# Input weights of gathered experts split by halves of their columns, with one low part in four made by GpSimd

### What is the reference?

```python
def _L3_ffn_ref(hidden_states, router_gate, gate_w, up_w, down_w):
    ...
    xe = x[tok_idx]
    h = jax.nn.silu(jnp.einsum('ech,ehi->eci', xe, gate_w)) * jnp.einsum('ech,ehi->eci', xe, up_w)
    ye = jnp.einsum('eci,eih->ech', h, down_w) * top_g[..., None]
    out = jnp.zeros_like(x).at[tok_idx.reshape(-1)].add(ye.reshape(-1, H))
    return out.reshape(B, S, H)
...
    x = x + _L0_ffn_ref(_layernorm(x, axis=-1), L0_ffn_gate_w, L0_ffn_w1, L0_ffn_w2)
    ...
    x = x + _L2_ffn_ref(_layernorm(x, axis=-1), L2_ffn_gate_w, L2_ffn_gate_b, L2_ffn_W1, L2_ffn_b1, L2_ffn_W2, L2_ffn_b2)
    ...
    x = x + _L3_ffn_ref(_layernorm(x, axis=-1), L3_ffn_router_gate, L3_ffn_gate_w, L3_ffn_up_w, L3_ffn_down_w)
    return x
```

### What was edited?

A half of an input weight is now a half of its columns (all 256 rows, 512 of the 1024 hidden columns), where it was a half of its rows. So the load takes two pieces of 2 KB for each partition where it took one of 4 KB, and the hidden products of the first half of the columns wait only for the first half's splits. Quarter 3 of each input weight's low part is made by GpSimd, in the queue between its gathers and its scatters. The order of the splits is new: in VectorE's quarters the input weights' low parts come ahead of h's low part, the output weights' (in layers 0 and 2) come last and a quarter later, and where the next step is full the tokens' low part comes in the last quarter before that quarter's other work (in layer 3 after the gating product). ScalarE makes the output weights' high parts later too. TensorE waits for the output weights by halves.

```diff
--- before.py
+++ after.py
@@ -1228,13 +1228,17 @@
             def quarters2(next_is_half):
                 if not lead:
                     return (0, 1, 2, 3), (), (), ()
-                return ((0, 1), (2, 3), (), ()) if next_is_half else ((0,), (1,), (2,), (3,))
+                return ((0, 1), (2, 3), (), ()) if next_is_half else ((), (0,), (1,), (2, 3))
 
             def x_after(next_is_half):
                 return 1 if next_is_half else 3
 
             def quarters(next_is_half):
                 return ((0, 1), (2, 3), (), ()) if next_is_half else ((0,), (1,), (2, 3), ())
+
+            def quarter(q):
+                at = q % 2 * F + q // 2 * (F // 2)
+                return slice(at, at + F // 2)
 
             turned_banks = (1, 3) if swiglu else (2, 3)
             half = [(NT + 1 - u) // 2 for u in range(2)]
@@ -1251,7 +1255,7 @@
             s_b2 = [signal(f"moe_b2_in{u}", 16 * half[u]) for u in range(2)] if b2 is not None else None
             s_hi = [signal(f"moe_w_high{m}", 4 * NT) for m in range(n_in)]
             s_hi2 = signal("moe_w2_high", 4 * NT)
-            s_split = [signal(f"moe_w_split{m}", 2 * NT, first=2) for m in range(n_in)]
+            s_split = [[signal(f"moe_w_split{m}_half{h}", (1 + h) * NT, first=1 + h) for h in range(2)] for m in range(n_in)]
             s_split2 = signal("moe_w2_split", 2 * NT, first=2)
             s_xT_ps = [signal(f"moe_xT_in_psum{u}", half[u]) for u in range(2)]
             s_xhi, s_xsplit = signal("moe_x_high", NT), signal("moe_x_split", NT)
@@ -1287,9 +1291,10 @@
 
                     for m in range(n_in):
 
-                        sp.wait_ge(*s_split[m](none_if_first(2 * s.t - 1 + h)))
-                        sp.dma_start(raw[m][:, h * F:(h + 1) * F],
-                                     w_ins[m][bass.ds(e, 1), h * P:(h + 1) * P, :].rearrange("a p f -> p (a f)"))\
+                        sp.wait_ge(*s_split[m][h](none_if_first((1 + h) * s.t)))
+                        sp.dma_start(raw[m].rearrange("p (c f) -> p c f", c=DC)[:, :, h * (F // 2):(h + 1) * (F // 2)],
+                                     w_ins[m][bass.ds(e, 1), :, h * (F // 2):(h + 1) * (F // 2)]
+                                     .rearrange("a (c p) f -> p (a c) f", p=P))\
                             .then_inc(s_raw[m][h].sem, 16)
 
                 def load_out(s, e, h):
@@ -1358,12 +1363,23 @@
                                              in_offset=bass.IndirectOffsetOnAxis(ap=ids_now[:, s.u, n:n + 1], axis=0))\
                             .then_inc(s_xin[s.u].sem, 16)
 
+                def low_last(s):
+                    part = quarter(3)
+                    for m in range(n_in):
+                        g.wait_ge(*s_hi[m](4 * s.t + 4))
+                        hi, lo = (z.rearrange("p c f -> p (c f)")[:, part] for z in in_parts[m][s.u])
+                        g.tensor_tensor(lo, raw[m][:, part], hi.bitcast(FP32), ALU.subtract).then_inc(s_split[m][1].sem, 1)
+
                 for k in range(3):
                     gather(Step(0, k))
+                for k in range(2):
+                    low_last(Step(0, k))
 
                 def step(s):
                     if s.at(3).exists():
                         gather(s.at(3))
+                    if s.at(2).exists():
+                        low_last(s.at(2))
                     g.wait_ge(*s_stored[s.u](16 * s.moved))
                     g.wait_ge(*s_y[s.u](s.it + 1))
                     g.tensor_copy(rows_now[:, s.u, 0:s.width], pair_rows[:, bass.ds(s.block, s.width)]).then_inc(s_rows.sem, 1)
@@ -1407,12 +1423,13 @@
                         t_eng.wait_ge(*(s_act, s_gated)[m](s.events + p - 1))
 
                 def hidden(s):
-                    for m in range(n_in):
-                        t_eng.wait_ge(*s_split[m](2 * s.t + 2))
                     t_eng.wait_ge(*s_xsplit(s.t + 1))
                     x_now = [x_cols(s, z) for z in range(2)]
                     for p in range(s.n):
                         for m in range(n_in):
+                            if p % (s.n // 2) == 0:
+                                h = p // (s.n // 2)
+                                t_eng.wait_ge(*s_split[m][h]((1 + h) * (s.t + 1)))
                             o = bank(p if n_in == 1 else 2 * m + p % 2)
                             hidden_bank_free(s, m, p)
                             if s.half:
@@ -1442,7 +1459,6 @@
                         ins.then_inc(s_turned.sem, 1)
 
                 def output(s):
-                    t_eng.wait_ge(*s_split2(2 * s.t + 2))
                     t_eng.wait_ge(*s_y[s.u](s.it))
                     left = [h_half(s.u, z) if s.half else h_part[s.u][z] for z in range(2)]
                     per_event = FC // s.n
@@ -1451,6 +1467,8 @@
                         for f in range(FC):
                             if n == 0 and f % per_event == 0:
                                 t_eng.wait_ge(*s_hsplit(s.events + f // per_event + 1))
+                            if n == 0 and f % (FC // 2) == 0:
+                                t_eng.wait_ge(*s_split2(2 * s.t + 1 + f // (FC // 2)))
                             ins = product(o, ([z[:, f, n * P:(n + 1) * P] for z in left],
                                               [out_parts[s.u * lead][z][:, f, :] for z in range(2)]),
                                           f == 0, f == FC - 1)
@@ -1489,8 +1507,8 @@
                     if q == 0:
                         if not s.first(2):
                             a.wait_ge(*s_hps(s.at(-1).events))
-                    a.copy(in_parts[m][s.u][0].rearrange("p c f -> p (c f)")[:, q * 512:(q + 1) * 512],
-                           raw[m][:, q * 512:(q + 1) * 512]).then_inc(s_hi[m].sem, 1)
+                    a.copy(in_parts[m][s.u][0].rearrange("p c f -> p (c f)")[:, quarter(q)], raw[m][:, quarter(q)])\
+                        .then_inc(s_hi[m].sem, 1)
 
                 def high2(s, q):
                     if q % 2 == 0:
@@ -1551,8 +1569,6 @@
                             high_gated(s, q - 2)
                         if not s.half and q >= 1:
                             high_gated(s, q - 1)
-                        if not s.half and q == FPAIRS - 1:
-                            high_gated(s, q)
                     elif not s.half:
                         a.wait_ge(*s_hps(s.events + q + 1))
                         if not s.first() or q >= 2:
@@ -1582,13 +1598,15 @@
                     if k == 1:
                         for p in range(FPAIRS):
                             activate(Step(0, 0), p)
+                        if swiglu:
+                            high_gated(Step(0, 0), FPAIRS - 1)
                     high_x(Step(0, k))
 
                 def step(s):
                     for q in range(4):
-                        for q2 in quarters2(s.at(1).half)[q]:
-                            if s.at(lead).exists():
-                                high2(s.at(lead), q2)
+                        if not lead:
+                            for q2 in quarters2(s.at(1).half)[q]:
+                                high2(s, q2)
                         if s.at(1).exists():
                             activate(s.at(1), q)
                         for q1 in quarters(s.at(1).half)[q]:
@@ -1599,18 +1617,24 @@
                             evict(s.at(-1))
                         if q == x_after(s.at(1).half) and s.at(2).exists():
                             high_x(s.at(2))
+                        if swiglu and q == FPAIRS - 1 and s.at(1).exists() and not s.at(1).half:
+                            high_gated(s.at(1), q)
+                        if lead and s.at(1).exists():
+                            for q2 in quarters2(s.at(1).half)[q]:
+                                high2(s.at(1), q2)
 
                 steps(a, step)
                 evict(Step(0, NT - 1))
 
             def vector(v):
                 def low(m, s, q):
+                    if q == 3:
+                        return
                     v.wait_ge(*s_hi[m](4 * s.t + q + 1))
-                    part = slice(q * 512, (q + 1) * 512)
-                    hi, lo = (z.rearrange("p c f -> p (c f)")[:, part] for z in in_parts[m][s.u])
-                    ins = v.tensor_tensor(lo, raw[m][:, part], hi.bitcast(FP32), ALU.subtract)
-                    if q % 2 == 1:
-                        ins.then_inc(s_split[m].sem, 1)
+                    hi, lo = (z.rearrange("p c f -> p (c f)")[:, quarter(q)] for z in in_parts[m][s.u])
+                    ins = v.tensor_tensor(lo, raw[m][:, quarter(q)], hi.bitcast(FP32), ALU.subtract)
+                    if q >= 1:
+                        ins.then_inc(s_split[m][q // 2].sem, 1)
 
                 def low2(s, q):
                     v.wait_ge(*s_hi2(4 * s.t + q + 1))
@@ -1695,21 +1719,26 @@
                         if not lead:
                             for q2 in quarters2(s.at(1).half)[q]:
                                 low2(s, q2)
```

(17 more changed lines are left out.)

### What did one profiled run look like?

One profiled execution on the slowest core, in us unless ns is written; L12 is line 12 of the kernel. 1 busy time (PEld: TensorE's weight loads), 2 busy tenths in 40 slices (PEclk: granted clock), 3 DMA queues, 4 the chain that ended last, 5 costly groups with the idle time before them and its releaser, 6 DMA issues.

```text
span 2057.5 us, 33125 instructions
## 1 busy us (share of the span) xinstructions
PE 1603.7 (78%) x10588; PEld 1486.5 (72%) x10588; DVE 1444.0 (70%) x2914; ACT 878.0 (43%) x1701; POOL 505.0 (25%) x596
## 2 busy tenths in 40 slices
PE   3886399998488788885764988984797289999993
PEld 3776398988477777774564988884687189999993
DVE  4875777775787466666347777775875669898985
ACT  2441356664234222222213666651342157666761
POOL 2431134443142100000001333332432113323221
PEclk9996699999699689997756999997898589999997
DMA  2001376764300200000014766653001247666654
GB/s 72 1 0 42 121 232 206 236 207 140 101 0 1 77 21 0 0 0 0 1 41 144 228 213 206 210 186 106 11 0 42 97 167 242 212 222 211 249 193 141
DMA packets 152994, 235.66 MB, mean 115 GB/s; under 512 B 18280, under 2 KB 120828, under 8 KB 152892
## 3 DMA queue, kind: packets, MB, share of 16 engines
q1 hardware_dynamic: 141660, 203.74, 30.3%
q0 software_dynamic: 11232, 30.69, 4.5%
HBM read 210.66 MB, written 23.72 MB: 114 GB/s over the span
## 4 chain that ended last, share of the span: by engine, by line
PE 52%; DVE 22%; issue 13%; POOL 5%; DMA 4%; ACT 3%; SPq 1%; DVEq 0%; POOLq 0%; ACTq 0%
PE psum L1382 10%; PE psum L1384 10%; PE psum L1383 10%; PE psum L1822 3%; PE psum L1823 3%; PE psum L1824 3%; PE psum L901 3%; DVE w_parts L1611 3%; POOL probs L486 3%; DVE h_parts L1643 2%; DVE x L1750 2%; PE psum L562 2%; PE psum L2032 1%; DMA arena<-xn_scratch,ids_now 1%; PE psum L913 1%
## 5 line engine op out<-in xcount | busy, mean ns | idle before, releaser
L1382 PE MATMUL psum<-xT_parts,w_parts 128*128 128x256 f32 x1024 | 310.1, 303 | 70.7 <-DVE xT_parts L1625 50.7
L1383 PE MATMUL psum<-xT_parts,w_parts 128*128 128x256 f32 x1024 | 305.5, 298 | 0.0
L1384 PE MATMUL psum<-xT_parts,w_parts 128*128 128x256 f32 x1024 | 304.9, 298 | 0.0
L1382 PE MATMUL psum<-w_parts,h_parts 128*128 128x256 f32 x936 | 272.5, 291 | 3.3 <-DVE w_parts L1619 3.3
L1382 PEld LDWEIGHTS psum<-xT_parts,w_parts 128*128 128x128 f32 x1024 | 213.5, 209 | 77.2 <-issue 67.3
L1384 PE MATMUL psum<-w_parts,h_parts 128*128 128x256 f32 x936 | 265.3, 283 | 0.0
L1383 PE MATMUL psum<-w_parts,h_parts 128*128 128x256 f32 x936 | 265.2, 283 | 0.0
L1611 DVE TENSOR_TENSOR w_parts<-arena,w_parts 128x512 fp32r<-128x512 f32 x368 | 236.5, 683 | 32.8 <-ACT w_parts L1492 32.7
L1492 ACT CAST w_parts<-arena 128x512 fp32r<-128x512 f32 x368 | 210.4, 625 | 111.0 <-DMA arena<-in_L_ffn_gate_w 38.1
L1503 ACT CAST w_parts<-arena 128x512 fp32r<-128x512 f32 x276 | 163.0, 625 | 148.1 <-PE psum L1384 124.6
L1383 PEld LDWEIGHTS psum<-xT_parts,w_parts 128*128 128x128 f32 x1024 | 213.9, 209 | 0.0
(11 more groups left out here) (343 smaller groups left out, 3552.3 us busy)
## 6 DMA issues: line engine op xcount, KB each, us to landing
arena<-in_L_ffn_w SPq DMA_DIRECT2D x92, 512.0 KB, 4.9
arena<-in_L_ffn_W SPq DMA_DIRECT2D x92, 512.0 KB, 5.3
arena<-in_L_ffn_gate_w SPq DMA_DIRECT2D x46, 512.0 KB, 5.8
arena<-in_L_ffn_up_w SPq DMA_DIRECT2D x46, 512.0 KB, 5.3
arena<-in_L_ffn_down_w SPq DMA_DIRECT2D x46, 512.0 KB, 6.1
y_back<-ys_scratch SPq DMA_DIRECT2D x48, 256.0 KB, 3.7
xn_scratch<-arena SPq DMA_DIRECT2D x3, 2048.0 KB, 7.5
arena<-in_L_ffn_b SPq DMA_DIRECT2D x23, 128.0 KB, 4.3
```

Of the source, the lines that this page charges most:

```text
L1382: t_eng.matmul(o, ah, bh, start=first, stop=False)
L1383: t_eng.matmul(o, ah, bl, start=False, stop=False)
L1384: return t_eng.matmul(o, al, bh, start=False, stop=last)
```

### How fast was the old version?

| what | value |
|---|---|
| median of 3 runs | 2060.03 us (2051.13 to 2064.55) |
| the profiled execution's own time | 2059.23 us |
| its span in the profile | 2057.5 us |
| TensorE busy (matmul) | 1603.7 us, 78% |
| VectorE busy | 1444.0 us, 70% |
| ScalarE busy | 878.0 us, 43% |
| GpSimd busy | 505.0 us, 25% |
| mean granted TensorE clock | 0.867 of full speed |

### Faster or slower?

The edit cost 0.7% of the run time.

The changed kernel took 2077.21 us (median of 10 runs, 2072.63 to 2082.16) against 2061.22 us for the kernel before on the same chip: a ratio of 1.007 with a 95% interval of 1.0048 to 1.0092, so 16 us slower, where 35 us less had been forecast.

What follows compares the result with a forecast made beforehand. The prediction took TensorE to bound the three gathered layers, idle mainly waiting for VectorE's low part of the tokens. It summed 33 us of waits plus 6 of clock minus 4 of later loads to 35 us, giving 2025 us, range 1998 to 2052.

Steps and rivals of the forecast that it cites:

- What bounds the kernel: Three gathered expert layers: TensorE bound, busy 220 of 236, 231 of 258, 332 of 345 us; idle nearly all one wait.
- three quarters of the 44 us as gone, 33 us: Gathered layers: TensorE's waits for the tokens' low part from VectorE (15.3, 21.5, 7.3 us) shrink by 33 us.
- the sum: Whole kernel: 33 us of waits plus 6 us of clock minus 4 us of later loads, 35 us faster.
- Four operations of about 0.68 us are 2.7 us: VectorE, full next steps of the first two layers: four low parts leave the queue ahead of the tokens' part, 2.7 us.
- An estimated 0.95 us for each 128x512 part: GpSimd's low part of the input weights: estimated duration, from 1.9 us for 128x1024; counted against the change.
- 6 us for a clock that falls less after fewer gaps: TensorE's granted clock in the gathered layers: some 6 us gained because fewer gaps lower it less.
- The loads at the start of each layer are issued later: Start of each layer: loads go out 1 to 2 us later, a loss of 4 us in all.
- The way to be slower: Loads wait behind later output splits and GpSimd, ScalarE waits for raw weights, its activations hold TensorE's banks; ending near 2090 us.
- price of 69 us: Cost of the strongest way to be slower: 2 us in half of the 69 steps, against a gain of 39.
- The chance of 0.10: Whole kernel: chance given to being slower by over 1%.
- 0.22: Whole kernel: chance given to a time within 1% of the kernel before.

### Why was the prediction wrong?

The main cause of the measured outcome is the new place of the output weights' splits in the gelu and relu layers (0 and 2). The loads of the output weights wait for these splits, the loads of the input weights stand behind them in the sync engine's queue, and so input weights come late though their own buffer has long been free. The change made the kernel 16 us slower; with that place alone put back it took 2029.1 us, 48 us less, and with the two loads exchanged in the queue and all else of the change kept 2038.9 us, under the 2061.6 us of the kernel before in either case.

A second cause kept the forecast gain from coming: while GpSimd subtracts, VectorE's subtractions and casts from SBUF mostly stand still. With the loads exchanged and every low part made by VectorE the kernel took 2008.3 us, 31 us less than with the loads exchanged alone.

Point by point:

- *What bounds the kernel.* TensorE in the three layers, and "nearly all" its idle time was the wait for the tokens' low part from VectorE, 15.3, 21.5 and 7.3 us. This reading held in the main: it is 44.1 of 56.1 us, though in the swiglu layer only 7.3 of 13.0.
- *The gain: "three quarters of the 44 us as gone, 33 us".* This step failed. The wait for the tokens' part over the whole program was 51.1 us before and 51.1 after: 8.7 us less in the relu layer, 1.4 and 7.3 more in the gelu and swiglu layers. The step counted VectorE's operations at their old durations, and they grew. With the loads exchanged alone the wait was still 49.6 us; without GpSimd's part as well it was 23.3, and with a subtraction by GpSimd put back that nothing reads, in two of the three layers, 42.2. So it was GpSimd's part, more than the late loads, that kept this wait up.
- *Late loads left at nothing in the sum.* The sum took 4 us for loads and no more. In the windows inside the gelu and relu layers ScalarE waited 51.2 and 50.7 us for input weights, for which it had not waited there before, and the two layers became 13.2 and 8.9 us longer.
- *"Four operations of about 0.68 us are 2.7 us" taken from ahead of the token part.* One of the four did not leave VectorE's time when it went to GpSimd. A low part took GpSimd 1304 ns (median), and of the 88 subtractions and casts from SBUF that met one on VectorE 66 stood still until it had ended: a cast of 0.44 us took 2.20, a subtraction of 0.69 us took 3.48 behind two. VectorE gave away 62.8 us and became 56.1 us busier. With a subtraction by GpSimd added that nothing reads, a kernel of 2008.3 us took 2036.8, so the holding is enough for a cost of this size. In the changed kernel the cost was mostly covered by the late loads: without GpSimd's part it took 2070.0 us, 7 us less, while with the loads in time the same removal was worth 31 us.
- *"An estimated 0.95 us for each 128x512 part" on GpSimd.* Mis-sized: 1.30 us. The estimate halved an operation on 1024 elements that took 1.9 us.
- *"6 us for a clock that falls less after fewer gaps".* No row of the kernel before shows this term, and 1.3 us of it came: over the three whole layers the same 6638 products were busy for 874.3 us against 875.6. In the inner windows of the three layers the granted clock rose from 0.97, 0.93 and 0.97 to 0.99, 0.95 and 0.98, but in layers 0 and 2 the gaps had become more, not fewer.
- *"The loads at the start of each layer are issued later", 4 us in all.* About right: from the first load's issue to the first activation it took 18.1, 16.9 and 22.1 us against 15.9, 13.7 and 22.5, which is 5 us in sum.
- *The way to be slower* was named: loads that wait in order behind output splits that come later. Its mechanism is the one that came. Its price of 69 us (2 us in half of the 69 steps, an assumed share) was over the 38 us that the exchange of the two loads undid and the 48 us that the old place of the splits did. The chance of 0.10 was for slower by over 1%; the 0.7% that was measured fell where 0.22 had been put. What could have raised it stood in the trace of the kernel before, in the waits of the sync engine inside layer 0 (252 to 488 us; total us, times, longest):

```profile
SPq L1298 <- DVE w_parts L1619: 144.9, 41, 10.9
SPq L1291 <- DVE w_parts L1611: 21.7, 27, 1.3
```

It waited 144.9 us for output weights' low parts and only 21.7 for input weights', so the output loads already were the ones that set when a load goes out. To place their splits a quarter later was to place every input load behind them later.

Loads in two pieces of 2 KB cost nothing that shows: the landing times are 4.7 and 5.0 us against 4.9 and 5.3.

The Trainium skill, page "SBUF — State Buffer", section "Who interferes with whom", states that VectorE and GpSimd share one pair of ports as an exclusive lock, and that a VectorE instruction with two inputs in SBUF contends with a GpSimd instruction that reads SBUF, while one with at most one SBUF input outside the two-port modes does not. The traces agree: the subtractions of two SBUF operands went from 686 to 842 ns, and the gating product, with one operand in PSUM, stayed at 684 ns, also where it ran beside GpSimd's subtraction. The cast has one input in SBUF and was held (437 to 652 ns), which agrees only if it ran in a two-port mode; no row here shows its mode. The Trainium skill's page "GPSIMD Engine Reference", section 4.1, gives about twice VectorE's time for an elementwise operation of two inputs; here it was 1304 against 683 ns.

Layer 3, the swiglu layer, became 4 us shorter from the end of layer 2 to its own, with no less waiting to show for it. From its first load of weights to its last scatter (1631.0 to 2032.2 us of the span before, 1653.8 to 2050.1 after) the same 2794 products were busy for 362.3 us against 366.4, and TensorE's idle time was 34.0 us against 34.9.

What stays open: why these products were busy for less, and whether 4 us are clear of noise; how the gain of the kernel of 2008.3 us divides between the halves of columns, the new order and the exchanged loads; and what the exchange would be worth in the kernel before. No run took these apart.

### What carries over to other kernels?

Before an operation is moved later, follow its completion into every queue that waits for it in order: a load whose buffer is free is still late if it stands behind one whose buffer isn't, and here to exchange two issues was worth 38 us. Elementwise work on two SBUF operands is not taken from a busy VectorE by giving it to GpSimd: price it by up to GpSimd's whole duration as time in which VectorE is held (here 124.8 us for 62.8 given away, and VectorE became 56.1 us busier), and give GpSimd what falls when VectorE is idle or reads PSUM. Two losses can cover each other, so undo them together as well as one by one: the exchanged loads alone were worth 38 us, GpSimd's part taken back alone 7, and both 69.

### What did the runs show of the hardware that was not expected?

While GpSimd subtracted two SBUF operands, VectorE's subtractions of two SBUF operands and its casts from SBUF to SBUF mostly did not go on: 66 of 88 that met one lasted until GpSimd's had ended (1.94 us for a cast of 0.44 beside a subtraction of 1.30), and VectorE's busy time rose by 54.5 us for 61.0 us of unread GpSimd work. Where VectorE's subtraction had come first it was GpSimd's that took longer, up to 1.8 us beside one instead of 1.3. Operations of VectorE with one operand in PSUM were not held: five gating products beside GpSimd's subtractions took 0.69 us, as the others did. The profile shows this as a longer busy time of VectorE and not as a wait, so the list of waits does not have it; it is seen in the means of the groups.
